# Gates of the last four batches, composed expert weights and the scaling of the output weights as steps of the delta phase

### What does this kernel compute?

```python
beta = sigmoid(x @ w_b) * 2.0                          # gates: one value per token and head
g = -exp(A_log) * softplus(x @ w_a + dt_bias)          # decay, summed along each chunk of 128 tokens
q, k, v = (silu(causal_conv(x @ w, conv)) for w, conv in ...)
S = S * exp(g_t); S += k_t (v_t - k_t S) beta_t; o_t = q_t S          # per head, in chunks
y = o * rsqrt(mean(o * o) + EPS) * norm_w * silu(x @ w_g)
attn = y @ w_out                                       # norm_w is folded into w_out by the kernel
V = x2 @ Wv.T + bv                                     # experts; the kernel multiplies the weights
r = V @ Wg.T + bg; pv = V @ Wp.T; h = silu(V @ W1[e].T + b1[e])       # Wv*W1, Wv*Wg, Wv*Wp once
```

### What was edited?

The gates of batches 12 to 15 and the composition of the expert weights leave the norm phase and become steps (`d_...`, `k_...`) of the first two slots of the delta phase. Their tiles lie in parts of the accumulator that the delta phase has not yet written, and three PSUM banks are kept across the phases. The round trip of the output weights through DRAM is dropped: each pair's weights are loaded raw and scaled on GpSimd by the step `c_ws` in lag 2 of the pair's first item. The norm phase issues three steps of constant building in a slot and not two, and the waits for its last stores are made by SyncE in the delta phase.

```diff
@@ SLOT_ORDER: lines of the new order that hold added steps; the other steps keep their order @@
+    b_Ve40.2 c_Z2.3 b_Ue40.2 b_sq0.1 d_ln.1 k_out.1 b_V11.2 c_y1.3 b_n0.1 b_M50.2 b_U11.2 c_u2.3 c_yT1.3 b_Ve11.2
+    b_Me50.2 b_kk0.1 b_V50.2 b_M21.2 b_Ue11.2 b_ss.1 c_yTe1.3 b_Me21.2 b_U50.2 c_SU2.3 b_rc.1 k_mix.1 x_mv.5 x_ve.5
+    c_O2.3 b_bm41.2 b_Ve50.2 b_w1.1 b_P0.2 x_rs.5 b_V21.2 b_Ue50.2 b_ev00.1 b_E1.1 b_ev01.1 b_kw.1 c_S2.3 d_add.1
+    b_Ve21.2 b_U21.2 a_proj2.1 d_turn.1 b_ktok.1 d_spt.1 d_beta.1 b_R0.2 c_sq2.3 c_m2.3 c_KS3.3 c_out1.3 d_cum.1
+    d_rmm.1 c_p2.3 b_M31.2 c_y2.3 x_sh.5 b_Ue21.2 a_cv2.1 a_tap21.1 b_F0.2 c_yT2.3 x_y0.5 x_y1.5 b_diag0.1 b_vT0.2
+    b_t20.1 c_acc1.3 a_tap22.1 c_R3.3 b_Me31.2 b_T0.2 a_tap23.1 d_cums.1 b_V31.2 b_gam.1 b_hi0.1 a_tanh2.1 a_proj3.1
+    b_Ve31.2 c_Z3.3 k_end.1 b_Tq0.1 b_bm00.1 b_vtok0.2 a_cv3.1 d_rows.1 c_yTe2.3 b_U31.2 b_bm51.2 a_silu2.1 b_M41.2
+    c_SU0.2 b_n1.1 b_ev11.1 b_Ue51.2 c_yTe3.3 b_V10.1 b_Ve10.1 b_U10.1 d_abs.0 d_max.0 d_exp.0 d_th.0 a_proj0 x_y2.5
+    c_R1.2 a_proj1 k_turn.0 c_Z1.2 b_t21.1 b_bm01.1 b_bm11.1 b_kqs.1 c_ws.2 b_Ue20.1 b_Ve20.1 b_M30.1 b_Tq1.1 a_tap03
+    k_cp.0 k_prod.0 c_y0.2 a_tanh0 b_bm21.1 b_vtok1.1 c_yT0.2 a_cv1 b_Me30.1 a_silu0 b_Tf1.1 b_hi1.1 c_yTe0.2 b_g1.1
...
@@ orders and constants @@
 NORM_ORDER = """
-    n_load n_xU.5 n_xn.4 n_xq.4 n_turn.4 n_xT.5 n_store.5 g_spt.8 g_beta.8 g_cum.8 g_rmm.8 n_ab.5 k_turn.5 n_bn.2 n_sh.3
-    n_mv.2 n_ve.2 n_build n_rs.2 k_cp.5 g_abs.6 g_max.6 g_exp.6 g_th.6 k_prod.6 k_out.6 k_mix.6 g_ln.7 g_add.7 g_turn.7
+    n_load n_xU.5 n_xn.4 n_xq.4 n_turn.4 n_xT.5 n_store.5 g_spt.8 g_beta.8 g_cum.8 g_rmm.8 n_ab.5 n_bn.2 n_sh.3
+    n_mv.2 n_ve.2 n_build n_rs.2 g_abs.6 g_max.6 g_exp.6 g_th.6 g_ln.7 g_add.7 g_turn.7
     g_cums.8 g_rows.8 g_out.8
 """.split()
 N_LAG = lags_of(NORM_ORDER)
 N_LAGS = max(N_LAG.values())
-BUILD = 2
+BUILD = 3
 WEIGHTS_AT = 12
 FIRST_LOADS_AT = 14
-WO_AT = 3
+
+
+def gate_tiles(acc):
+
+    flat = acc[:, NTILE - 32:NTILE - 16, :].rearrange("p m d -> p (m d)")
+    part = lambda k, n: flat[:, k * T:k * T + n]
+    return part(0, H), part(1, 1), part(2, T), part(3, T), part(4, 16 * H), part(5, T)
 
...
-        xT = [sb(f"n_xT{p}", [P, KT, T]) for p in range(NX)]
+        xT = [acc[:, (CH + p) * CH:(CH + p + 1) * CH, :].rearrange("p (k m) d -> p k (m d)", k=KT) for p in range(NX)]
...
-        wo, normw = sb("n_wo", [P, NP, 2 * D]), sb("n_normw", [P, 1])
         turn = [[ctx.enter_context(nc.psum_tensor(f"n_turn{p}{k}", [P, T], F32)) for k in range(KT)] for p in range(2)]
-        ab = [ctx.enter_context(nc.psum_tensor(f"n_ab{p}", [P, T], F32)) for p in range(2)]
-        gt, gr = [ctx.enter_context(nc.psum_tensor(f"n_g{p}", [P, T], F32)) for p in range(2)]
+        ab = [ctx.enter_context(nc.psum_tensor("n_ab", [P, T], F32)), late[0]]
+        gt, gr = late[1:]
         s = Steps(nc, ctx)
...
-            n = t - WO_AT
-            if 0 <= n < NP:
-                if n >= 2:
-                    sp.wait_ge(s_ws, n - 1)
-                sp.dma_start(wo[:, n], w_out[n].rearrange("p h d -> p (h d)")).then_inc(s_wo[n % 2], 16)
-            n = t - WO_AT - 4
-            if 0 <= n < NP:
-                sp.wait_ge(s_ws, n + 1)
-                sp.dma_start(wo_dram[n].rearrange("p h d -> p (h d)"), wo[:, n]).then_inc(s_out, 16)
-
-        def scale_wo():
-
-
-            pool.wait_ge(s_small, 16 * 6)
-            for n in range(NP):
-                pool.wait_ge(s_wo[n % 2], 16 * (n // 2 + 1))
-                pool.tensor_scalar(wo[:, n], wo[:, n], normw[:, 0:1], 0.5 * DV ** 0.5, ALU.mult,
-                                   ALU.mult).then_inc(s_ws, 1)
-                yield
-
-        scaling = scale_wo()
...
+        def build(t):
+            if (yield "n_build"):
+                for k in range(BUILD):
+                    next(later, None)
+
+        for t in range(NB + N_LAGS):
+            loads_later(t)
+            threads = [(build(t), 0)]
+            for lag in range(N_LAGS + 1):
+                if active(t - lag, NB):
+                    threads += [(tile(t - lag), lag), (second(t - lag), lag)]
+                    if (t - lag) % 4 == 3 and t - lag < NB - 1:
+                        threads.append((decay((t - lag) // 4), lag))
+            issue_slot(N_LAG, threads)
+        for k in later:
+            pass
+        landing = [(s.sem(f"n_xT_out{q}"), 16 * NB // NX) for q in range(NX)] + [(s_row, 16 * (NB // 4 - 1)), (s_raw, 16 * 7)]
+        ctx.finish([sem for sem, _ in landing])
+        return landing, s_raw
...
+        alog, dtb, grown, soft, rate, rows = gate_tiles(acc)
+        s.series("d_act", ["d_abs", "d_exp", "d_th"])
         s_wp, s_wd, s_wq, s_wa = [ctx.semaphore(n) for n in ("e_pe", "e_dve", "e_pool", "e_act")]
+        s_last, s_made = ctx.semaphore("d_rows_out"), ctx.semaphore("e_made_out")
+        n_wd = 1 + 2 * KT + 2
+
+        def last_decay():
+
+
+            g, HALF = NB // 4 - 1, P // 2
+            z, gt, gr = bu, cs, co
+            by_chunk = rate.rearrange("p (k j r) -> p k j r", k=CH, j=4)
+            at = lambda v, n: v[n * HALF:(n + 1) * HALF, :]
+            units = lambda v: v.rearrange("p (x r) -> p x r", r=H)
+            by_pair = lambda v: v.rearrange("p (x q h) -> p q x h", q=NP, h=2)
+            tok = lambda n: gate_tok[n][:, 0:NIT * NU].rearrange("p (q x) -> p q x", q=NP)[:, :, 4 * g * NU:4 * (g + 1) * NU].rearrange(
+                "p q (x h) -> p q x h", h=2)
+            if (yield "d_abs"):
+                s.done(act.activation(at(grown, 0), at(z, 0), ACT.Abs, bias=dtb[0:HALF, :]), "d_abs")
+            if (yield "d_max"):
+                s.need(dve, 0, "d_abs")
+                s.done(dve.tensor_scalar(at(soft, 0), at(z, 0), dtb[0:HALF, :], 0.0, ALU.add, ALU.max), "d_max")
+            if (yield "d_exp"):
+                s.need(act, 0, "d_abs")
+                s.done(act.activation(at(grown, 0), at(grown, 0), ACT.Exp, scale=-1.0), "d_exp")
+            if (yield "d_th"):
+                s.done(act.activation(at(soft, 1), at(z, 1), ACT.Tanh, scale=0.5), "d_th")
+            if (yield "d_ln"):
+                s.need(act, 0, "d_exp")
+                s.done(act.activation(at(grown, 0), at(grown, 0), ACT.Ln, bias=1.0), "d_ln")
+            if (yield "d_add"):
+                s.need(dve, 0, "d_ln", "d_max")
+                s.done(dve.tensor_tensor(at(soft, 0), at(soft, 0), at(grown, 0), ALU.add), "d_add")
+            if (yield "d_turn"):
+                s.need(pe, 0, "d_add", "d_th")
+                to = gt[:].rearrange("p (y k r) -> p y k r", y=8, k=CH)
+                for m in range(CH):
+                    ins = pe.transpose(to[:, :, m, :], soft[:, m * P:(m + 1) * P], c["ident"][:])
+                s.done(ins, "d_turn")
+            if (yield "d_spt"):
+                s.need(dve, 0, "d_turn")
+                of_batch = lambda j: gt[:, 4 * j * H:4 * (j + 1) * H].rearrange("p (k r) -> p k r", k=CH)
+                for j in range(4):
+                    ins = dve.tensor_tensor(by_chunk[:, :, j, :], of_batch(j),
+                                            alog.unsqueeze(1).broadcast_to([P, CH, H]), ALU.mult)
+                s.done(ins, "d_spt")
+            if (yield "d_beta"):
+                s.need(dve, 0, "d_turn")
+                s.done(dve.tensor_scalar(tok(1), by_pair(gt[:, 16 * H:32 * H]), 1.0, None, ALU.add), "d_beta")
+            if (yield "d_cum"):
+                s.need(pe, 0, "d_spt", "d_beta")
+                for j in range(4):
+                    ins = pe.matmul(gt[:, 4 * j * H:4 * (j + 1) * H], c["upper"][:], by_chunk[:, :, j, :], start=True,
+                                    stop=True)
+                s.done(ins, "d_cum")
+            if (yield "d_rmm"):
+                pe.wait_ge(s_wd, n_wd)
+                for m in range(CH):
+                    ins = pe.matmul(gr[0:HALF, m * P:(m + 1) * P], rate[:, m * HALF:(m + 1) * HALF], c["upper"][:],
+                                    start=True, stop=True)
+                s.done(ins, "d_rmm")
+            if (yield "d_cums"):
+                s.need(dve, 0, "d_cum")
+                s.done(dve.tensor_copy(tok(0), by_pair(gt[:, 0:16 * H])), "d_cums")
+            if (yield "d_rows"):
+                s.need(act, 0, "d_rmm")
+                s.done(act.mul(rows[0:HALF, :], gr[0:HALF, :], -1.0), "d_rows")
 
         def compose():
 
 
             wv, wvn, w1e, bvb, wr, bvc, alpha, ew, made = raw_weights(acc)
-            first, cross = turn[0][0], (turn[0][1], turn[0][0])
-            tall = ab[0][:, 400:480]
-            n_wd = 1 + 2 * KT + 2
+            first, cross = halves[0], (halves[1], halves[0])
+            tall = co[:, 400:480]
             if (yield "k_turn"):
                 pe.wait_ge(s_raw, 16 * 7)
-                s.need(pe, NB - 2, "n_xT")
-                s.need(pe, NB - 2, "n_xU")
                 for m in range(KT):
                     for k in range(KT):
```

(145 more changed lines are left out.)

94 lines of the change are left out of this document (10 added, 84 removed).

### Where does the old version spend its time?

The page is one execution under the profiler, slowest core; times in us unless marked ns, Lnnn a source line. Parts: engine busy times, 40 slices in busy tenths (PEclk is TensorE's granted clock), DMA queues, the critical chain, the costliest instruction groups (busy, mean ns, idle before and its releaser), DMA issues. The chain is left out here.

```text
span 4784.3 us, 141006 instructions
## 1 busy us (share of the span) xinstructions
PE 4666.3 (98%) x44336; PEld 3736.5 (78%) x44336; DVE 4141.1 (87%) x9914; ACT 3394.4 (71%) x10287; POOL 3148.3 (66%) x4511
## 2 busy tenths in 40 slices
PE   6999999999999999999999999999999999999797
PEld 4788888888888888888888888888888888888565
DVE  5888888888888888888888888888888889998576
ACT  5677777777777777777777777777777777777443
POOL 5666666666666666666666666666666666777465
PEclk9999999999999999999999999999999999999899
DMA  6111111111111111111111111111111111111010
GB/s 218 33 44 36 40 53 33 44 33 50 35 44 34 43 51 34 44 33 50 35 44 33 44 48 38 44 33 50 35 44 33 44 46 49 56 51 44 20 41 32
DMA packets 209038, 217.15 MB, mean 45 GB/s; under 512 B 17475, under 2 KB 180437, under 8 KB 208341
## 3 DMA queue, kind: packets, MB, share of 16 engines
q1 hardware_dynamic: 208340, 208.26, 13.9%
HBM read 188.41 MB, written 19.79 MB: 44 GB/s over the span
## 5 line engine op out<-in xcount | busy, mean ns | idle before, releaser
L981 DVE SCALAR_TENSOR_TENSOR cv<-ps_a,wqkv,cv 128x511 f32<-128x511 f32 (+2 forms) x1536 | 1147.5, 747 | 182.5 <-ACT cv L974 162.3
L1186 POOL TENSOR_TENSOR bm<-bat,mask 128x256 f16<-128x256 f32 x1536 | 1029.2, 690 | 0.0
L966 PE MATMUL ps_a<-xin,wqkv 128*128 128x512 f32 x2048 | 1002.1, 612 | 4.3 <-PEq L108 2.8
L1236 ACT ACTIVATE m<-b 128x256 f16<-128x256 f32 x1536 | 595.9, 388 | 378.3 <-PE b L1231 378.3
L974 ACT ACTIVATE cv<-ps_a,wqkv 128x512 f32<-128x512 f32 x512 | 351.9, 687 | 560.9 <-PE ps_a L966 560.8
L1247 DVE TENSOR_TENSOR tt<-tt,b 128x256 f16<-128x256 f16 x1536 | 637.6, 415 | 116.7 <-PE b L1242 116.3
L1289 ACT CAST tt<-bu 128x256 f16<-128x256 f32 x1536 | 578.1, 376 | 1.3 <-PE bu L1284 0.6
L1421 PE MATMUL ps_a<-wout,yT 128*128 128x256 f32 x2048 | 546.8, 389 | 0.5 <-ACT yT L1415 0.5
L966 PEld LDWEIGHTS ps_a<-xin,wqkv 128*128 128x128 f32 x2048 | 350.0, 191 | 252.1 <-issue 252.1
L1114 PE MATMUL ps_b<-wgate,xin 128*128 128x256 f32 x2048 | 494.9, 384 | 0.2 <-DVE vtok L1137 0.2
L1163 DVE SCALAR_TENSOR_TENSOR bat<-ps_a,w,dec 128x256 f32<-128x256 f32 x1024 | 435.6, 478 | 46.7 <-DVE w L1033 27.8
(11 more groups left out here) (235 smaller groups left out, 12239.9 us busy)
## 6 DMA issues: line engine op xcount, KB each, us to landing
xin<-xT_scratch SPq DMA_DIRECT2D x128, 512.0 KB, 4.0
grow<-g_scratch SPq DMA_DIRECT2D x256, 256.0 KB, 4.6
gam<-g_scratch SPq DMA_DIRECT2D x256, 96.0 KB, 2.8
n_x<-in_x SPq DMA_DIRECT2D x16, 512.0 KB, 5.4
xT_scratch<-n_xT SPq DMA_DIRECT2D x16, 512.0 KB, 6.1
out_y<-e_yo SPq DMA_DIRECT2D x16, 512.0 KB, 2.6
gate_tok<-in_x SPq DMA_DIRECT2D x56, 128.0 KB, 2.8
wqkv<-in_w_qkv SPq DMA_DIRECT2D x32, 128.0 KB, 3.1
```

The lines of the kernel that those rows point to most:

```text
L966: ins = pe.matmul(ps[:], wqkv[:, k, j * P:(j + 1) * P], xin[p][:, k, :], start=k == 0, stop=k == KT - 1)
L981: s.done(dve.scalar_tensor_tensor(y[:, r:], ps[:, 0:T - r], tap[:, j, TAPS - 1 - r:TAPS - r], y[:, r:], ALU.mult, ALU.add), f"a_tap{j}{r}")
L1186: s.done(pool.tensor_tensor(half_of(bm[:, l, units(g), :], l, 1), half_of(bt[:, units(g), :], l, 1), half_of(c["mask"][:, l, :].unsqueeze( ...
L1236: s.done(act.mul(half_of(m1[:, l, units(g), :], l, 0), half_bank(bank, l), -1.0), f"b_Me{l}{g}")
```

### How fast was the old version?

| what | value |
|---|---|
| median of three runs | 4790.73 us |
| the profiled execution | 4785.6 us, span 4784.3 us |
| TensorE matmul busy | 4666.3 us, 98% |
| VectorE busy | 4141.1 us, 87% |
| ScalarE busy | 3394.4 us, 71% |
| GpSimd busy | 3148.3 us, 66% |
| moved by DMA | 217.15 MB, mean 45 GB/s |
| DMA in the first fortieth of the span | busy 6 tenths, 218 GB/s |
| granted TensorE clock over the run | 0.991 |

### Did it help?

Change in run time: -0.28%.

| kernel | median us | runs | ratio to before, 95% interval |
|---|---|---|---|
| before | 4789.31 (4785.00 to 4792.02) | 8 | 1 |
| after | 4778.50 (4769.86 to 4781.61) | 8 | 0.9972 [0.9963, 0.9981] |

The medians of this table lie 10.8 us apart, 0.23%. The ratio that the runs give is 0.9972, 0.28%, and its interval holds gains from 0.19% to 0.37%: faster beyond doubt, faster by over 0.2% probably.

A forecast was written before the change was run, and what follows sets the result against it. The prediction took the kernel, where the change acts, to be bound by two latency chains, not a full engine. Its terms, -12.6 + 5.7 - 5 + 2 = -9.9 us, gave 4781 us; it predicted 4780 us, range 4769 to 4791 us.

The forecast's parts named there:

- this tail: Between norm and delta phases: last gates, from 87.50 to 100.10 us, no longer stand alone; 12.6 us removed.
- The give-back in the first two slots: Delta phase's first two slots: the moved work costs 5.7 us there, on ScalarE, TensorE and VectorE.
- adding ScalarE's delay to the path: Delta phase's second slot: Ln between Exp and Tanh costs two table loads of 1.28 us plus 0.6 us, 3.2 us charged.
- the other term: Delta phase's second slot: turns, sums and copies on TensorE and VectorE, some 6 us, about 2.5 us charged.
- The dropped round trip: Norm phase: 4.2 MB of output weights' transfers, 11.7 us of DMA time, no longer made; 5 us counted as gain.
- The switches of pairs: Delta phase: GpSimd's scaling at each of seven pair switches, off the path, costs 0.3 us each, 2 us in all.
- how the kernel could come out at 4808 us: Pair switches: GpSimd waits for landing and scales about 1.5 us, TensorE feels all; 7 times 4.1 us, 29 us; slower 0.08.
- the sum of my four terms: Whole kernel: -12.6 + 5.7 - 5 + 2 = -9.9 us, or 4781 us.

### Why was the prediction nearly right, and where it was not?

I had said 4780 us, faster by over 0.2% with a chance of 0.54; the kernel took 4778.5 us (ratio 0.9972, interval 0.9963 to 0.9981). My range, 4769 to 4791 us, reached up to the time before, so that the time fell into it says little; the steps say more.

**The main cause is that two chains no longer stand alone between the phases.** Before, the gates of the last four batches ran after the last gate product with nothing beside them but the composition of the expert weights; the first matmul of the delta phase followed 14.8 us behind that product. After the change it follows 1.5 us behind it: 13.3 us gained. With gates and composition moved, but the output weights still sent through DRAM and two steps of constant building in a slot, the kernel took 4779.3 us, 10.6 us under the kernel before (0.9974, 0.9963 to 0.9984): about the whole gain. I had counted 12.6 us for this tail, the gates' chain from its first step to its last. That was right; the other 0.65 us came from the handing over between the phases, which shrank from 2.17 to 1.52 us.

**Of the two chains the gates' is the one that held the end, but both had to go.** With the gates put back and the rest of the change kept, the distance was 15.1 us and the kernel took 4789.0 us (0.9993, 0.9984 to 1.0003): moving the composition alone takes nothing out of the tail, as it ran in the gates' shade. With the composition put back and the gates moved it was 9.3 us and 4784.1 us (0.9986, 0.9976 to 0.9996). I had treated the tail as one block, which was right for the sum.

**The give-back in the first two slots was put on the wrong engine.** I charged 5.7 us: 3.2 for ScalarE, for the Ln with its two table loads, and 2.5 for the added steps of TensorE and VectorE. The step that failed is adding ScalarE's delay to the path. With an Exp in place of the Ln, and no table loads, the decays behind them came 2.9 us sooner, but TensorE's next steps came at the same distance behind the squares of k and q, ScalarE's work just ahead of the loads, to within 0.2 us, compared with a kernel that had the loads and the same clock up to there. One of the two loads was not even new: the kernel before had one of its own in the first slots (1.28 us at 106.60 us). What delays the path is the other term. TensorE's queue was taken for 5.2 us by the gates' turn and sums, 1.9 us of it waiting for VectorE, and in all five kernels with the gates' steps a transposition behind them came 27 to 29 us after the phase's first matmul, in the three without them 21 to 23 us. Part of this is caught up before the first product with the output weights. The profiled pair shows 2.8 us there (74.1 us from the first matmul, 71.3 before), but with a granted clock of 0.95 over the stretch against 0.91. Kernels of like clock differ by 2.6 and 4.2 us, and two more kernels with the same added steps had 75.5 and 78.1 us. So 5.7 us was probably too much, by how much is not settled, and the 2.8 us is one execution's figure. The Trainium skill, "ScalarE: Activation LUTs", section "What ACT_TABLE_LOAD costs", gives about 1283 ns for the load, and the trace agrees (1.28 us); it adds about 1380 ns of draining to each switch, which this trace does not show: the load starts 0.01 us behind the end of the squares (102.15 us), and the Ln at 103.46 us, 0.02 us behind the end of its load.

**The dropped round trip was charged too high for this change, and part of it was eaten by another line of the same change.** I counted 5 us; the norm phase's last product came 1.9 us sooner. With the round trip alone dropped it came 3.6 us sooner, with the change but two steps of constant building per slot 3.9 us, and four kernels with three steps had it 0.8 to 2.3 us sooner. So the trip is worth 3.6 to 3.9 us there and the third constant step gives about 2 us of it back. I had not priced that line of the diff at all. At the end of the kernel the trip alone is worth 4.6 us by the medians (4785.2 against 4789.9; 0.9989, 0.9980 to 0.9999). With the gates and the composition moved, the kernel with the trip kept and two constant steps is 10.6 us faster than before, with the trip dropped and two steps 16.8 us, with the trip dropped and three steps 10.8 us. That looks as if the third step took back what the trip gave, but the intervals of the three (0.9963 to 0.9984, 0.9954 to 0.9979, 0.9963 to 0.9981) overlap.

**The switches of pairs cost nothing.** I charged 0.3 us for each of seven. The scaling takes 0.70 us on GpSimd and its load has landed by then (issued at 3924.1, landed within 2.7 us, scaled at 3930.2). Between the first and the last output product the kernel took 4279.2 us before and 4278.6 after, and 4278.6 too with gates and composition moved and no scaling step at all. I had also described how the kernel could come out at 4808 us, with GpSimd standing at each switch for the landing and for 1.5 us of scaling, and TensorE feeling all of it; neither wait arose.

**Not foreseen at all: the clock of TensorE outside the full slots moves as much as the terms of my sum.** The expert phase has the same code in all kernels, and from the issue of its first load to that of its last store it took 326.0 us in the profiled execution before and 331.0 after, 325.4 to 330.9 us in the others. The same 1280 matmuls were busy 275.1 us before and 280.6 after. The windows view (stretch, us, busy of PE, PEld, DVE, ACT, POOL, granted clock, DMA share, GB/s), kernel before, four stretches of 20 us in it:

```profile
4555.58:4575.58 20.00, 18.82 (x96) 14.12 (x96) 15.95 (x78) 9.94 (x20) 13.57 (x9) 1.00 0.07 28
4575.58:4595.58 20.00, 19.11 (x97) 13.66 (x95) 16.28 (x92) 10.26 (x21) 14.01 (x9) 1.00 0.07 27
4595.58:4615.58 20.00, 19.08 (x98) 14.17 (x96) 16.59 (x80) 9.54 (x21) 15.01 (x7) 1.00 0.06 26
4615.58:4635.58 20.00, 18.23 (x82) 13.42 (x83) 14.11 (x69) 9.99 (x21) 13.34 (x8) 0.91 0.07 28
```

and kernel after, the same stretches behind the same load:

```profile
4542.64:4562.64 20.00, 19.11 (x98) 14.45 (x98) 16.07 (x77) 9.95 (x20) 14.11 (x8) 1.00 0.07 28
4562.64:4582.64 20.00, 19.11 (x97) 13.62 (x96) 16.08 (x91) 9.74 (x20) 13.76 (x9) 1.00 0.07 27
4582.64:4602.64 20.00, 19.11 (x81) 14.13 (x80) 13.42 (x66) 8.32 (x18) 11.67 (x7) 0.83 0.06 26
4602.64:4622.64 20.00, 19.11 (x89) 14.29 (x88) 14.93 (x80) 9.81 (x21) 13.34 (x7) 0.91 0.07 27
```

In the third, the clock was 0.83 and not 1.00, and TensorE did 81 matmuls and not 98; in the first two it was 1.00 in both. Over the whole phase the matmuls' busy time grew by 5.6 us and the phase by 5.0, so the profiled spans differ by 8.1 us where the expert load is 13.0 us sooner. Why the clock fell there and not in the execution before was not settled: no run changed it on purpose.

So the sum of my four terms, -9.9 us, stood close to the measured -10.8 in part by luck, by terms that missed on both sides. Against the two profiled executions the tail was 0.7 us too small, the norm phase 3.1 too large, the first slots 2.9 too dear, the switches 2 too dear, and 5 us of clock in the expert phase no term had. By the terms of the trace it is -13.3 - 1.9 + 2.8 - 0.6 + 5.0 = -8.0 us, the 8.0 us at the last store.

### What carries over to other kernels?

What stands between two phases with nothing to overlap is paid in full, however small its busy time: here some 12 us of short dependent steps, which became cheap steps in the half-empty first slots of the next phase. Ask of several chains in such a tail which one holds its end, since moving the shorter one alone brings nothing. Price every line of a change that touches a fuller engine, even a constant such as a number of steps per slot: this one took back half of what the dropped traffic gave the norm phase. Charge a moved step to the engine whose queue the next steps stand in: here the moved table loads were hidden, and TensorE's small turns and sums were not.

### What did the runs show of the hardware?

- The granted clock in a fill of a pipeline is not set by the instructions alone. Two kernels with the same instructions up to that point had 0.81 and 0.50 in the same 8 us, and work that hid behind another wait at 0.81 held the next step up by 2 us at 0.50. The Trainium skill, "TensorE: Matmul & The Clock Gate", Part 1, says that the same kernel runs a different number of matmuls at the lower clock from run to run. The two traces agree, with 0.81 and 0.50.
- A switch of ScalarE's table cost 1.28 us, with 0.01 us ahead of the load and 0.02 us from its end to the next activation.
- The same 1280 matmuls of the expert phase were busy 274.7 to 280.7 us in eight profiled executions, and the phase took 325.4 to 331.0 us.
- Dropping 4.2 MB from a phase in which the DMA engines were busy 0.76 of the time made the phase 3.6 us shorter, against the 11.7 us that these bytes take at the phase's full rate.
